# Low parts of two q and k blocks on GpSimd, value rows split between ScalarE and GpSimd

## What was changed

The low parts of blocks 2 and 3 (q1, k1) go from VectorE to GpSimd, as an addition of the bias in place and a subtraction. Value rows are written by ScalarE (scaled, without bias), and GpSimd adds their bias in place. A few semaphores of VectorE's constants are merged.

```diff
 # GpSimd
+            def low_rows(i):
+                n, m = QK[i]
+                pool.wait_ge(S["qk_hi"], i + 1)
+                g.tensor_scalar(tn[:, i % 2], tn[:, i % 2], pv(bqk, 2 * "qk".index(n) + m), None, ALU.add) \
+                    .then_inc(S["qk_b"], 1)
+                pool.wait_ge(S["qk_b"], i - 1)
+                sub(stage[n, m][:, 1], tn[:, i % 2], stage[n, m][:, 0].bitcast(F32)).then_inc(S["qk_lo"], 1)
+
+            def value_bias(u):
+                pool.wait_ge(S["v_rows"], 2 * u + 2)
+                for t in (2 * u, 2 * u + 1):
+                    rows = vaug[:, t, :, 0:DH]
+                    g.tensor_tensor(rows, rows, bv[:].rearrange("p (h d) -> p h d", d=DH), ALU.add).then_inc(S["vaug"], 1)
+
+            low_rows(2)
             diagonals(0, 0)
+            low_rows(3)
+            value_bias(0)
             diagonals(1, 1)
...
             ffn_low(0)
+            value_bias(1)
             ffn_low(1)
 # ScalarE
+            def value_rows(u):
+                act.wait_ge(S["rnt"], 1)
+                act.wait_ge(S["vaug_ones"], 1)
+                act.wait_ge(S["v_ps"], u + 1)
+                for t in (2 * u, 2 * u + 1):
+                    f(vaug[:, t, :, 0:DH], v_ps[:, t % 2 * D:(t % 2 + 1) * D].rearrange("p (h d) -> p h d", d=DH), ACT.Copy,
+                      scale=pv(rnt, t)).then_inc(S["v_rows"], 1)
+
+            value_rows(0)
...
                 act.wait_ge(S["turned"], i + 1)
+                if i == 0:
+                    act.wait_ge(S["qk_lo"], len(QK))
...
+                    if (c, kt) == (1, 0):
+                        value_rows(1)
 # VectorE
-            def value_rows(u):
-                dve.wait_ge(S["rnt"], 1)
-                dve.wait_ge(S["vaug_ones"], 1)
-                dve.wait_ge(S["v_ps"], u + 1)
-                for t in (2 * u, 2 * u + 1):
-                    stt(vaug[:, t, :, 0:DH], v_ps[:, t % 2 * D:(t % 2 + 1) * D].rearrange("p (h d) -> p h d", d=DH),
-                        pv(rnt, t), bv[:].rearrange("p (h d) -> p h d", d=DH), ALU.mult, ALU.add).then_inc(S["vaug"], 1)
...
-                if hd in (0, 1):
-                    low_qk(hd + 2)
-                if hd in (1, 5):
-                    value_rows(hd // 4)
 # TensorE, values(1)
-                    pe.wait_ge(S["vaug"], 2)
+                    pe.wait_ge(S["v_rows"], 2)
```

More of the change, by code:

```diff
@@ L77 @@
         "consts vaug_ones cprod cv_norm cv tb xs_hi xs_lo up_hi up_lo sqx ssq rms r0 "
-        "down_abs wsum wq_chain down_q c3 small base beta "
+        "down_abs wsum wq_chain c3 base beta "
         "gate_done gelu val_done h qchain q qT_ps qT down x1 x1T_ps x1T x1_hi x1_lo x1_last "
         "gen_ps acc accT gen_f g_hi g_lo l1d_ps dn_f dn_hi dn_lo l1u_ps x2 "
-        "sq mean ln rn h_hi h_lo w_hi w_lo wo_hi wo_lo bqk_ps bqk qk_ps qk_f qk_hi qk_lo rnt_ps rnt v_ps vaug "
+        "sq mean ln rn h_hi h_lo w_hi w_lo wo_hi wo_lo bqk_ps bqk qk_ps qk_f qk_hi qk_b qk_lo rnt_ps rnt v_ps v_rows vaug "
         "fills sel rows_ps rows_first zeros units q0_stored k0_stored stored1 q0_ring k0_ring ring1 mx_ready mx diag turned mrow st exp av oaug denb lnd rec on on_hi on_lo "
@@ L732, in quantise_down @@
                 v.tensor_scalar(dq[:].rearrange("p k n -> p (k n)"), down_raw[:], 1.0, None, ALU.min) \
-                    .then_inc(S["down_q"], 1)
+                    .then_inc(S["wq_chain"], 1)
             def later_constants():
@@ L741, in later_constants @@
                 dve.wait_ge(S["tb"], KD)
-                v.tensor_tensor(w2[:], vecs[:, V_W], vecs[:, V_W], ALU.mult).then_inc(S["small"], 1)
+                v.tensor_tensor(w2[:], vecs[:, V_W], vecs[:, V_W], ALU.mult).then_inc(S["c3"], 1)
                 dve.wait_ge(S["cv"], 1)
-                v.tensor_tensor(afob[:], cv[:, C_AF], vecs[:, V_OB], ALU.mult).then_inc(S["small"], 1)
+                v.tensor_tensor(afob[:], cv[:, C_AF], vecs[:, V_OB], ALU.mult).then_inc(S["c3"], 1)
                 v.tensor_tensor(c3[:], tb[:], vecs[:, V_B], ALU.add).then_inc(S["c3"], 1)
-                dve.wait_ge(S["c3"], 1)
+                dve.wait_ge(S["c3"], 3)
                 v.tensor_tensor(c3[:], c3[:], vecs[:, V_W], ALU.mult).then_inc(S["c3"], 1)
-                dve.wait_ge(S["c3"], 2)
-                v.tensor_tensor(c3[:], c3[:], vecs[:, V_B], ALU.add).then_inc(S["small"], 1)
+                dve.wait_ge(S["c3"], 4)
+                v.tensor_tensor(c3[:], c3[:], vecs[:, V_B], ALU.add).then_inc(S["c3"], 1)
             def residual(n):
@@ L1068, in down @@
                 if n == 0:
-                    pe.wait_ge(S["down_q"], 1)
+                    pe.wait_ge(S["wq_chain"], 6)
                 else:
```

## The program it belongs to

```python
def _ada_rmsnorm(x, t, gamma_w, beta_w):
    gamma = (t @ gamma_w.T)[:, None, :]
    beta = (t @ beta_w.T)[:, None, :]
    return gamma * _rmsnorm(x) + beta

def _attention(x, W_q, W_k, W_v, W_o):
    q, k, v = split(x @ W_q.T), split(x @ W_k.T), split(x @ W_v.T)
    attn = softmax(scale * einsum('bnqd,bnkd->bnqk', q, k))
    o = einsum('bnqk,bnkd->bnqd', attn, v)
    return o.transpose(0, 2, 1, 3).reshape(b, l, dm) @ W_o.T

x = x + a_alpha * _attention(_ada_rmsnorm(x, t, ...), W_q, W_k, W_v, W_o)
x = x + f_alpha * _swiglu(_ada_rmsnorm(x, t, ...), gate_w, hidden_w, out_w, out_b)
```

## The kernel as it stood

| what | before |
|---|---|
| time, median of 3 runs | 217.0 us (216.88 to 217.57) |
| the profiled execution's own time | 217.13 us |
| its span, slowest core | 215.3 us (cores 212.6 to 215.3) |
| TensorE busy | 187.0 us (87%) |
| VectorE busy | 137.8 us (64%) |
| ScalarE busy | 97.9 us (45%) |
| GpSimd busy | 53.6 us (25%) |

### One profiled run, no edit

The page is one execution under the profiler, slowest core; times in us unless marked ns, Lnnn a source line. Parts: engine busy times, 40 slices in busy tenths (PEclk is TensorE's granted clock), DMA queues, the critical chain, the costliest instruction groups (busy, mean ns, idle before and its releaser), DMA issues.

```text
span 215.3 us, 3092 instructions; the slowest of 8 cores (212.6 to 215.3 us)
## 1 busy us (share of the span) xinstructions
PE 187.0 (87%) x1148; PEld 124.7 (58%) x1148; DVE 137.8 (64%) x295; ACT 97.9 (45%) x149; POOL 53.6 (25%) x62
## 2 busy tenths in 40 slices
PE   4369999989699969897977998979797999999990
PEld 1148565657352235664745445433377999999850
DVE  0384899646747055789878869670136787787552
ACT  2363304120431034441386738768873864454452
POOL 4303000010114506222030995693350000000000
PEclk9959999999999999999999999999999999999999
DMA  4999999999999569655995000000000000000002
GB/s 113 278 321 354 339 350 311 360 339 350 333 324 278 202 193 371 244 137 205 145 129 67 2 4 0 3 1 1 3 0 0 3 0 0 3 3 3 0 0 97
DMA packets 8072, 31.60 MB, mean 147 GB/s; under 512 B 1416, under 2 KB 2104, under 8 KB 5496
## 3 DMA queue, kind: packets, MB, share of 16 engines
q1 hardware_dynamic: 7624, 30.34, 46.2%
q10 hardware_dynamic: 432, 1.05, 1.7%
HBM read 28.72 MB, written 2.62 MB: 146 GB/s over the span
## 4 chain that ended last, share of the span: by engine, by line
PE 65%; DVE 13%; DMA 9%; ACT 6%; SPq 3%; issue 2%; ACTq 0%; DVEq 0%
PE pair L996 20%; PE pair L1219 7%; PE val_ps L996 5%; PE gate_ps L996 5%; PE pair L1198 5%; PE pair L1205 4%; DMA kring<-k_parts 4%; PE gen_up_ps L1023 4%; DMA condw<-in_cond_w 3%; PE gen_down_ps L1023 3%; SPq L323 3%; PE pair L1005 3%; DVE mx L902 2%; PE y_ps L1073 2%; DVE xres L682 1%
## 5 line engine op out<-in xcount | busy, mean ns | idle before, releaser
L902 DVE TENSOR_REDUCE mx<-pair 128x1 f32<-128x512 f32 x64 | 40.6, 685 | 10.4 <-PE pair L1198 10.2
L482 ACT ACTIVATE pbuf<-pair 128x1024 f32<-128x1024 f32 x32 | 32.0, 1022 | 21.7 <-PE pair L1213 11.0
L1198 PE MATMUL pair<-kring,qpad 128*128 128x512 f32 x64 | 25.4, 440 | 4.7 <-DVE mx L902 2.6
L1205 PE MATMUL pair<-qpad,kring 128*128 128x512 f32 x64 | 20.2, 406 | 1.4 <-ACT pbuf L482 1.4
L1198 PEld LDWEIGHTS pair<-kring,qpad 128*128 128x128 f32 x64 | 11.9, 188 | 15.7 <-DVE mx L902 8.4
L1219 PE MATMUL pair<-pbuf,vaug 128*32 128x512 f32 (+1 forms) x160 | 15.2, 511 | 0.0
L1205 PEld LDWEIGHTS pair<-qpad,kring 128*128 128x128 f32 x64 | 11.2, 188 | 5.9 <-ACT pbuf L482 3.3
L996 PE MATMUL gate_ps<-up_hi,xs_lo 128*128 128x512 f32 x16 | 7.4, 464 | 5.7 <-DVE up_lo L702 5.4
L482 ACT ACTIVATE p_hi<-pf 128x256 fp32r<-128x256 f32 x16 | 6.7, 420 | 12.1 <-DVE pf L682 12.1
L1005 PE MATMUL pair<-ident_b 128*128 128x512 bf16 x44 | 12.1, 382 | 0.0
L482 ACT ACTIVATE qT<-qT_ps 128x1024 bf16<-128x1024 bf16 x4 | 4.1, 1020 | 17.5 <-PE qT_ps L1063 17.5
(11 more groups left out here) (244 smaller groups left out, 464.8 us busy)
## 6 DMA issues: line engine op xcount, KB each, us to landing
chunk<-in_gen_w SPq DMA_DIRECT2D x16, 1024.0 KB, 16.4
up_raw<-in_up_wT SPq DMA_DIRECT2D x4, 512.0 KB, 9.5
down_raw<-in_down_wT SPq DMA_DIRECT2D x1, 1024.0 KB, 12.8
fgate_raw<-in_gate_wT SPq DMA_DIRECT2D x1, 1024.0 KB, 7.1
fhid_raw<-in_hid_wT SPq DMA_DIRECT2D x1, 1024.0 KB, 10.2
fout_raw<-in_out_wT SPq DMA_DIRECT2D x1, 1024.0 KB, 12.3
k_parts<-k_stage SPq DMA_DIRECT2D x2, 512.0 KB, 2.9
qpad<-q_parts SPq DMA_DIRECT2D x6, 128.0 KB, 4.7
```

Of the source, the lines that this page charges most:

```text
L482: return nc.scalar.activation(out, in_, fn, **kw)
L902: v.tensor_reduce(mx[:, n:n + 1], mx_bank((hd, qt)), AX, ALU.max).then_inc(S["mx"], 1)
L1198: mm(mx_bank((hd, qt)), qpad[:, hd, qt * P:(qt + 1) * P], kring[:, hd // 2, :], start=True, stop=True) \
L1205: ins = mm(st_ps[kt % 2][:, hd % 2], kring[:, c, kt * P:(kt + 1) * P], qpad[:, hd, :], start=True, stop=not by_diag)
```

## Expected

Bound by a transfer, not VectorE: the last k rows' low part, its store and fourteen loads. 217.0 us plus 2.9 for the later low part and some tenths for the dearer addition made 220.2 us, range 218.2 to 222.8.

## Measured

New time over old: 1.0267, so slower.

The changed kernel takes 224.16 us (median of 5 runs, 223.2 to 236.79) beside 217.57 us of the kernel before (median of 5 runs, 216.88 to 240.25) on the same chip. Some executions of either kernel, as those of 236.79 and 240.25 us, fall in a slower state of the chip, and ratios are taken over the others alone. The ratio is 1.0267 (95% interval 1.0213 to 1.0321), about 5.8 us slower. The profiled execution took 223.20 us; the span of its slowest core, core 6, is 221.4 us (216.5 to 221.4).

A forecast was written before the change was run, and what follows sets the result against it.

The forecast's parts named there:

- What bounds the stretch: Before head 8: a transfer, not VectorE, bounds; last k rows' low part, store, fourteen loads; TensorE already idles 1.16 us.
- the q rows' earlier low part gains nothing: In the sync queue: the q rows' store stands behind the first half's loads, so its earlier low part gains nothing.
- The low part of the k rows ends 2.9 us later: On GpSimd behind both diagonals: the last k rows' low part ends near 101.45 against 98.53 before, 2.9 us later.
- the cheap price: On GpSimd: the bias addition, between the 0.61 us cast and 1.28 us subtraction, was taken at 0.65 us.
- Loads that start later land later by as much: Fourteen loads before head 8: they need both stores, are bound by what transfers move; the last lands near 120.5.
- the half clock: TensorE at the loads: it idles about 5 us; a fall to half clock would add 1 to 2 us.
- 1.5 us of running ahead: Before head 8: work taken off VectorE lets TensorE and ScalarE run ahead perhaps 1.5 us, only reaching the wait sooner.
- GpSimd's bias additions lie ahead of it, in idle time: On GpSimd: the value rows' bias additions lie ahead of the loads' landing, in idle time; nothing behind gets shorter.
- The way to not slower: Fourteen loads start later, land no later; TensorE's 1.16 us wait goes, 215.9 us; faster 0.09, within 0.3% 0.07.

## Review

### Why the prediction was wrong: the right wait, too small a sum

The change made the kernel slower, 224.16 us against a forecast of 220.2 (range 218.2 to 222.8), ratio 1.0267 (1.0213 to 1.0321). The main cause is that the low part of the last k rows, moved to GpSimd, stands there behind both diagonals and takes longer than on VectorE. Times here are counted from a mark that the change leaves alone, the start of the second layer's residual, as medians over the cores. The store of these rows goes out 3.4 us later (19.67 to 23.05), and TensorE goes on with head 8, the first that needs the second half's rows, nearly 4 us later (38.63 to 42.58). After an idle time of 5.6 to 8.0 us it then works at half clock, which costs about 2 us more. With that one low part back on VectorE, TensorE went on at 38.35 and 4.3 of the 6.0 us came back; with only the value rows back on VectorE, the ratio stayed at 1.0255.

- **What bounds the stretch.** The prediction named the wait for the second half's loads, behind the last k rows' low part and store. That held: the chain of waits takes the same way after the change. It also held that the q rows' earlier low part gains nothing: their store went out at 17.3 us, before the change at 17.4.
- **The low part of the k rows ends 2.9 us later.** The mechanism was right, the size was not quite. The addition of a bias was put between a cast and a subtraction of the same shape (0.61 and 1.28 us) and priced near 0.65 us; it took 1.57 us, more than either. The diagonal ahead of it took 1.04 us in place of 1.48. So it was 2.9 + 0.9 - 0.4, or 3.4 us. Of these, 1.1 us is the later start behind the diagonals, and 2.3 us the dearer operations (2.9 us on GpSimd in place of 0.67 on VectorE). The Trainium skill, GPSIMD Engine Reference, section 4.1 Engine selection, has two-input elementwise work about twice as slow on GpSimd as on VectorE, and one-input work near line rate. By that rule the cheap price was the one to take; the trace agrees for the cast (0.61 us), but not for this addition with a scalar from each partition, and the measurement decides.
- **Loads that start later land later by as much.** They did, and a little more: the store and loads together took 19.5 us (42.58 - 23.05) against 19.0. On the slowest core the store alone took 4.32 us in place of 2.77.
- **The step that failed: the half clock was left outside the sum.** The prediction had TensorE idle for "about 5 us" and said that a fall of the clock "would add 1 to 2 us", but added nothing for it. Its own terms (1.16 us of before, 1.5 us of running ahead, 2.9 us of later landing) make 5.6 us of idle time. TensorE idled 8.0 us on the slowest core: the 1.2 us of before, 4.6 us of later landing, and 2.2 us by which it ran ahead. All eight cores then ran at a granted clock of 0.66 to 0.80 in the mean of 115 to 130 us, where before every core had 1.00. From head 8 to the end of the attention the work took 48.4 us in place of 46.5. With useless products filling the wait the clock stayed at 1.00, that stretch took 46.6 us, and the end came 2.5 us sooner. The Trainium skill, TensorE: Matmul & The Clock Gate, section HAM oscillation, describes this: a long enough wait for data makes the matmuls behind it begin at half rate. The trace agrees, 0.54 in the stage behind the wait. So the 6.0 us are 3.95 us of later landing, of which the sum had 3.2, and 2 us of half clock, of which it had none.
- **"GpSimd's bias additions lie ahead of it, in idle time".** This was wrong for the second one, though it cost nothing here. It stands behind 4.7 us of other work on GpSimd and ended 43.2 us from the mark on the slowest core (121.16 in its trace), behind the start of head 8 and still 6.95 us ahead of the weighing products that need it (128.11). Moved ahead in the changed kernel, it changed nothing (142.40 us from the residual to the end against 142.22). With the loads landing in time again, it made TensorE wait: 0.2 to 3.0 us on five cores with the k rows' low part back on VectorE, 1.0 to 2.2 us on seven cores with that low part ahead of the diagonals.
- **The way to not slower**, loads landing no later in spite of a later start, was seen on one core of one run alone: with the value rows back on VectorE, TensorE went on there at 38.21 us after a store at 23.05, and ended at 136.03, as a core of the kernel before.

Open stays in part why the kernel with both waits mended, the low part ahead of the diagonals and the second bias addition ahead of the output weights' low part, is not faster than the kernel before (ratio 1.0035, 1.0001 to 1.007). In its trace, of the longest of its ten executions, the three cores that kept their clock ended sooner than any core before (134.60 to 135.49 us against 135.69 to 136.63) and the two with the lowest clock (0.77 in 115 to 130 us) at 139.69 and 140.39. The spans and mean clocks of eight shorter executions agree: cores with a mean clock of 0.983 or more have a median span of 212.6 us, against 214.2 before. That the falling clock takes the gain is argued from this and not shown by a run.

### What to carry to other kernels

An operation that moves to a less busy engine takes a place in that engine's order, and the place decides whether its higher price shows: here the same two operations ahead of the diagonals and not behind them brought the ratio from 1.0267 to 1.0047. An engine that is freed ahead of a wait only idles longer at it. Price the work behind such a wait as well: here TensorE came back at half clock after 5.6 to 8.0 us of idle time, and that cost about 2 us. Where one wait is moved, look for the next one that it hid: the second bias addition of the value rows held up nothing while the loads were late, and held TensorE up by 1.0 to 2.2 us on seven cores once they were not.

### What the hardware showed that was not expected

- On GpSimd an addition of a per-partition scalar, 128x512 in place, took 1.57 us, longer than a subtraction of two such tiles (1.28 to 1.29 us) and 2.6 times a cast of that shape (0.61 us).
- The store of 512 KB of k rows took 2.65 to 4.40 us to land on the cores of the changed kernel.
- The granted clock fell on all eight cores of the changed kernel, whose TensorE idled 5.6 to 8.0 us at the loads, and on none of the kernel before, with up to 1.4 us. With 4.2 to 5.3 us, in the kernel with the value rows back on VectorE, it fell on the seven cores that waited so long. Below that it was mixed: with the k rows' low part back on VectorE one core idled 3.3 us there and kept 1.00, another 3.0 us and had 0.77 in the mean of 115 to 130 us.
